# Pair and triple products with a matmul and layer norm: all products and sums on VectorE, three small pairs between packed stretches

## The edit

Every product of gathered rows and every sum moves from GpSimd to VectorE, and every store of products from GpSimd's queue to ScalarE's. PROD_AT and SUMS_AT fix the unit before which VectorE makes each; the 36 packed ones are spread in even steps from the fifth joined pair to the start of the last big one, and their gathers are issued with the pair in which they are used. The pairs (26, 30), (25, 29) and (24, 28) leave the beginning of the joined pairs; the packs are cut into four stretches of nine, and one of the three pairs stands between each two. Each of the first three stretches is drained for itself (four drains). The plain groups 34, 33 and 32 move from between the pairs into the head. The packs' ring of raw weights has 12 slots in place of 20.

```diff
--- before.py
+++ after.py
...
     bank: int
     m: int
     column: int
+    lead: int
 @dataclass
...
     loads: tuple = ()
-JOINED = [(26, 30), (25, 29), (24, 28), (20, 27), (19, 23), (18, 22), (13, 17), (12, 16), (14, 21), (11, 15),
-          (9, 10), (7, 8),
-          (6, 5), (4, 3), (2, 1), (0, -1)]
+JOINED = [(20, 27), (19, 23), (18, 22), (13, 17), (12, 16), (14, 21), (11, 15),
+          (9, 10), (7, 8), (6, 5), (4, 3), (2, 1), (0, -1)]
+BIG = len(JOINED)
+JOINED += [(26, 30), (25, 29), (24, 28)]
 CAP = 2 * CHUNKS
 LAST = 6
-RINGS = RAW - CHUNKS + 2
+RINGS = 12
+LATE_AT = {"B11": 12, "B12": 14, "B21": 16, "B22": 18}
+LATE_EXTRA = [RAW - 1]
+NORM_AT = 20
 def chunks_of(q):
...
 SMALL = [(g, 1, tiles_of(g)) for g in range(GROUPS - 1, -1, -1) if g not in ALONE]
 _alone = [(g, ALONE[g], tiles_of(g)) for g in (-1, *range(GROUPS)) if g in ALONE and ALONE[g] <= tiles_of(g)]
-BETWEEN = dict(enumerate(SMALL[5:8] + [h for h in _alone if h[1] <= CAP]))
-HEAD = SMALL[:5] + SMALL[8:] + [h for h in _alone if h[1] > CAP]
+BETWEEN = {4: h for h in _alone if h[1] <= CAP}
+HEAD = SMALL[:-2] + [h for h in _alone if h[1] > CAP]
 ALONE_GROUPS = len(HEAD)
+HEAD += SMALL[-2:]
 UNITS, LOADS, DRAINS, ADDS = [], [], [], []
 ITEM_FIRST = {}
...
     return len(UNITS) - 1
-def add_drain(unit, bank, m, column):
-    DRAINS.append(Drain(unit, bank, m, column))
+def add_drain(unit, bank, m, column, lead=2):
+    DRAINS.append(Drain(unit, bank, m, column, lead))
     _bank_drain[bank] = len(DRAINS)
...
 SUM = {}
 LAST_PAIR = {}
 PAIR_FIRST = []
-for _q, (_i, _k) in enumerate(JOINED):
+def joined_pair(_q):
+    global _regions, _t_count
+    _i, _k = JOINED[_q]
     _c = chunks_of(_q)
     _extra = min(tiles_of(_i), CAP) - 2 * _c
     SUM[_q] = D + 1 + _q
     PAIR_FIRST.append(len(UNITS))
-    _shift = 3 * (_q % 2) if _c == 2 else 0
-    if _q and chunks_of(_q - 1) > 2:
+    _shift = 3 if _c == 2 else 0
+    if 0 < _q < BIG and chunks_of(_q - 1) > 2:
         _regions = {"B11": _regions["B22"], "B12": _regions["B21"], "B21": _regions["B11"], "B22": _regions["B12"]}
-    _at = {kind: base + _shift for kind, base in _regions.items()}
+    _at = {kind: base + _shift for kind, base in _regions.items()} if _q < BIG else LATE_AT
     _load = {}
     for _kind, _g in (("B11", _i), ("B12", _k), ("B21", _i), ("B22", _k)):
         _load[_kind] = add_load(_kind, range(_at[_kind], _at[_kind] + _c), group=_g, chunks=_c)
-    _places = [CHUNKS * (n + 1) - 1 for n in range(_extra)]
+    _places = [CHUNKS * (n + 1) - 1 for n in range(_extra)] if _q < BIG else LATE_EXTRA[:_extra]
     if _extra:
         _load["E"] = add_load("E", _places, group=_i, e=2 * _c + _extra, n=_extra)
     _last = {}
...
             if _what in ("P6", "P7", "P3") and _at0 == 0:
                 UNITS[_u].bank_free = tuple(_bank_drain[b] for b in UNITS[_u].banks)
             _last[_what] = _u
-        if _q == len(JOINED) - 1:
+        if _q == BIG - 1:
             LAST_PAIR[_what] = len(UNITS)
         for _of, _done, _half, _col in (("P1", "P1", 0, _i), ("P5", "P5", 1, _k), ("P6", "P6", 0, _k),
...
         _slot_lo[_s], _slot_t[_s] = _last["P2"] + 1, _t_count
     for _s in _places:
         _slot_lo[_s] = _last["E"] + 1
+for _q in range(BIG):
+    joined_pair(_q)
     if _q in BETWEEN:
         _g, _lo, _hi = BETWEEN[_q]
-        _slots = [CHUNKS * n + 2 for n in range(_hi - _lo + 1)] if _lo == 1 else [RAW - 1]
-        plain_group(len(HEAD) + _q, _g, _lo, _hi, _slots, 4)
+        plain_group(len(HEAD) + _q, _g, _lo, _hi, [RAW - 1], 4)
 PAIR_END = len(UNITS)
+STRETCH = PACKS // (len(JOINED) - BIG + 1)
 FINAL_BANK = 0
-_final_banks = tuple(range(FINAL_BANK, FINAL_BANK + BT))
+PACK_UNIT = {}
 for _n in range(PACKS):
     _s = _n % RINGS
+    _stretch, _within = divmod(_n, STRETCH)
+    _bank = FINAL_BANK if _stretch == len(JOINED) - BIG else BT
+    PACK_UNIT[_n] = len(UNITS)
     _load0 = add_load(f"K{_n % 8}", [_s], pack=_n)
-    _u = add_unit("pack", _load0, _s, 1, pack=_n, banks=_final_banks, opens=_n == 0)
+    _u = add_unit("pack", _load0, _s, 1, pack=_n, banks=tuple(range(_bank, _bank + BT)), opens=_within == 0)
     _slot_lo[_s] = _u + 1
-PACK_UNIT = {n: PAIR_END + n for n in range(PACKS)}
+    if _within == STRETCH - 1 and _bank != FINAL_BANK:
+        for _m in range(BT):
+            add_drain(_u, _bank + _m, _m, ONE, 3)
+        joined_pair(BIG + _stretch)
 N_UNITS = len(UNITS)
-FIRST_SUMS = len(DRAINS)
 PACK_COUNT = {}
...
 CHUNK_ORDER = [1, 2, 8, 7, 3, 4, 5, 6]
 TILE_ORDER = [e for c in CHUNK_ORDER for e in ((2 * c, 2 * c - 1) if c > CHUNKS else (2 * c - 1, 2 * c))]
 S_ORDER = [c for c in CHUNK_ORDER if c <= CHUNKS]
-BUILDS = [("first", 1), ("first", 2), ("S", 1), ("K", 2), ("S", 2)] + [("T", PT - n) for n in range(4)]
-for _c in S_ORDER[2:]:
-    BUILDS += [("K", _c), ("S", _c)]
+BUILDS = [("first", 1), ("first", 2), ("K", 2), ("S", 1), ("T", PT), ("T", PT - 1), ("S", 2), ("T", PT - 2), ("T", PT - 3),
+          ("K", 3), ("S", 3), ("K", 4), ("K", 5), ("S", 4), ("S", 5), ("K", 6), ("S", 6)]
 BUILDS += [("two", n) for n in range(TWOS)]
 BUILT = {b: n + 1 for n, b in enumerate(BUILDS)}
-PACK_TIME = {9 + n: range(6 * n, 6 * n + 6) for n in range(PACKS // 6)}
-BUILD_AT = {("S", 1): 4, ("K", 2): 6, ("S", 2): 8,
-            ("T", PT): 9, ("T", PT - 1): 10, ("T", PT - 2): 11, ("T", PT - 3): 12,
-            ("K", 3): 16, ("S", 3): 18, ("K", 4): 21, ("S", 4): 23, ("K", 5): 25,
-            ("S", 5): PAIR_FIRST[1] + 4, ("K", 6): PAIR_FIRST[2] + 4, ("S", 6): PAIR_FIRST[3] + 4}
+BUILD_AT = {("K", 2): 8, ("S", 1): 9,
+            ("T", PT): 12, ("T", PT - 1): 13, ("S", 2): 13, ("T", PT - 2): 15, ("T", PT - 3): 16,
+            ("K", 3): 22, ("S", 3): 24, ("K", 4): 25, ("K", 5): 28, ("S", 4): 29,
+            ("S", 5): 33, ("K", 6): PAIR_FIRST[1] + 4, ("S", 6): PAIR_FIRST[2] + 6}
+PROD_AT = {2: 3, 3: 4, 4: 8, 5: 9, 6: 11, 7: 12, 8: 17, 9: 18, 10: 20, 11: 21, 12: 23, 13: 24, 14: 27, 15: 28}
+SUMS_AT = {5: 1, 10: 2, 20: 3, 26: 4, 30: 5, PAIR_FIRST[1] + 8: 6}
+FIRST_PACK, LAST_PACK = PAIR_FIRST[4] + 6, PAIR_FIRST[BIG - 1]
+PACK_TIME = {}
+for _k in range(PACKS):
+    PROD_AT[PT + _k] = FIRST_PACK + _k * (LAST_PACK - FIRST_PACK) // PACKS
+    PACK_TIME.setdefault(max(q for q in range(BIG) if PAIR_FIRST[q] + 6 <= PROD_AT[PT + _k]), []).append(_k)
+PRODS_BEFORE = {}
+for _f, _u in PROD_AT.items():
+    PRODS_BEFORE.setdefault(_u, []).append(_f)
+STORE_LAG = 5
 for _n in range(TWOS):
-    BUILD_AT["two", _n] = PAIR_FIRST[-1] + 11 + 2 * _n if _n < CHUNKS // 2 else PACK_UNIT[2 * _n] - 5
+    BUILD_AT["two", _n] = PAIR_FIRST[BIG - 1] + (11, 13, 19)[_n] if _n < 3 else PACK_UNIT[2 * _n] - 5
 BUILDS_BEFORE = {}
 for _b in BUILDS[SELECTED:]:
     BUILDS_BEFORE.setdefault(BUILD_AT[_b], []).append(_b)
-TWO_PLACES = [(c, at, used) for at, used in ((0, "P1"), (4, "P6"), (6, "P7"), (2, "P4")) for c in range(0, CHUNKS, 2)]
+TWO_PLACES = [(c, at, used) for at, used in ((0, "P1"), (4, "P6"), (6, "P7"), (2, "P4")) for c in (2, 4) if (c, at) != (2, 2)]
 def built_for(unit):
...
             sp.dma_start(bias, b.to_broadcast([P, OUT])).then_inc(acc_in, 16)
             for f in range(GATHER, PT):
                 gather(f)
-            for q in range(len(JOINED)):
+            for q in range(BIG):
                 for n in later_loads[q]:
                     load(n)
                 for n in PACK_TIME.get(q, ()):
...
                 load_two(d)
             d = TWO_SLOTS
             for n in range(PACKS):
+                if n % STRETCH == STRETCH // 2 and BIG + n // STRETCH < len(JOINED):
+                    for k in later_loads[BIG + n // STRETCH]:
+                        load(k)
                 while d < TWOS and BUILD_AT["two", d - TWO_SLOTS] + 4 <= PACK_UNIT[n]:
                     load_two(d)
...
                 load_two(d)
                 d += 1
...
         @block.gpsimd
         def _(pool):
+            def ones(f):
+                n = LEAD if f < PT else D - LEAD
+                if f < PT:
+                    pool.wait_ge(first_prod, SELECTED)
+                else:
+                    pool.wait_ge(prod_ready, prod_count(f - GATHER))
+                nc.gpsimd.memset(right[0:n, f % GATHER, :], 1.0).then_inc(ones_set, 1)
+            nc.gpsimd.memset(scale[:, :, ONE:ONE + 1], 1.0).then_inc(scales_ready, 1)
+            pool.wait_ge(scales_ready, 1)
+            ones(TILE_ORDER.index(PT))
+            pool.wait_ge(x_in, 16)
+            for q, (i, k) in enumerate(JOINED):
+                i, k = (ONE if g < 0 else g for g in (i, k))
+                nc.gpsimd.tensor_tensor(scale[:, :, SUM[q]:SUM[q] + 1], scale[:, :, i:i + 1], scale[:, :, k:k + 1],
+                                        ALU.add).then_inc(scales_ready, 1)
+            ones(PT)
+        @block.scalar
+        def _(act):
             def store(f):
                 s = prod_slot(f)
-                if f < SELECTED:
-                    pool.wait_ge(first_prod, f + 1)
-                else:
```

(63 more changed lines are left out.)

## The computation

```python
def _L0_rec_ref(x, W, b, gamma, beta):

    def _combo_idx(d):
        pairs = np.array(list(itertools.combinations(range(d), 2)), dtype=np.int32)
        trips = np.array(list(itertools.combinations(range(d), 3)), dtype=np.int32)
        return (pairs, trips)
    d = x.shape[1]
    pairs, trips = _combo_idx(d)
    pw = x[:, pairs[:, 0]] * x[:, pairs[:, 1]]
    tp = x[:, trips[:, 0]] * x[:, trips[:, 1]] * x[:, trips[:, 2]]
    feats = jnp.concatenate([x, pw, tp], axis=1)
    h = feats @ W + b
    mu = jnp.mean(h, axis=-1, keepdims=True)
    var = jnp.var(h, axis=-1, keepdims=True)
```

## Baseline

| What | Value |
|---|---|
| median of three runs | 891.09 us (890.01 to 891.53) |
| time of the profiled execution, its span | 890.28 us, 888.5 us |
| TensorE busy, matmuls | 861.9 us (97%), 3734 |
| VectorE busy | 744.1 us (84%) |
| ScalarE busy | 321.7 us (36%) |
| GpSimd busy | 129.4 us (15%) |
| TensorE waiting for a low half of weights from VectorE | 13.4 us in 12 waits |
| low half `w_lo`, 128x1024, on VectorE | 203 times, mean 1.29 us |
| drain `acc`, 128x512, on VectorE | 284 times, mean 0.743 us |
| matmuls that ran in 300 to 400, 400 to 500, 500 to 600 us | 443, 435, 438 |
| first product from the selection on VectorE (L847) | starts at 12.00 us, takes 0.70 us |
| VectorE busy in 140 to 160, 160 to 180 us | 18.95, 18.71 us |

### One profiled run, no edit

The page is one execution under the profiler, slowest core; times in us unless marked ns, Lnnn a source line. Parts: engine busy times, 40 slices in busy tenths (PEclk is TensorE's granted clock), DMA queues, the critical chain, the costliest instruction groups (busy, mean ns, idle before and its releaser), DMA issues.

```text
span 888.5 us, 10553 instructions
## 1 busy us (share of the span) xinstructions
PE 861.9 (97%) x3734; PEld 703.1 (79%) x3734; DVE 744.1 (84%) x832; ACT 321.7 (36%) x374; POOL 129.4 (15%) x149
## 2 busy tenths in 40 slices
PE   7799899999999999999999999999999999999996
PEld 4677687787888888888887878888888888888885
DVE  4788989988999988879899897998998988965426
ACT  3333233422333433333333333334333435445321
POOL 3746003000000000003140040500404100000000
PEclk9999999999999999999999999999999999999998
DMA  8885531350135141429492845828449271359701
GB/s 232 246 251 151 190 122 56 131 190 13 36 119 196 54 154 36 142 94 293 179 297 83 267 147 209 277 83 287 139 177 291 92 271 50 119 186 274 186 1 47
DMA packets 74686, 141.41 MB, mean 159 GB/s; under 512 B 9305, under 2 KB 9305, under 8 KB 74633
## 3 DMA queue, kind: packets, MB, share of 16 engines
q1 hardware_dynamic: 66889, 120.22, 42.5%
q0 software_dynamic: 4144, 13.57, 4.0%
q10 hardware_dynamic: 3600, 6.95, 2.6%
HBM read 126.09 MB, written 14.61 MB: 158 GB/s over the span
## 4 chain that ended last, share of the span: by engine, by line
PE 81%; DVE 10%; issue 4%; POOL 2%; DMA 1%; SPq 1%; ACT 0%; DVEq 0%; ACTq 0%; POOLq 0%
PE psum L959 27%; PE psum L961 27%; PE psum L960 27%; DVE acc L893 4%; DVE w_lo L866 3%; DVE w_raw L883 2%; DMA right<-x_t 1%; SPq L643 1%; PE psum L952 1%; DVE a_lo L859 0%; DMA w_raw<-sel 0%; ACT w_hi L826 0%; POOL sums L744 0%; POOL prod L731 0%; POOL scale L768 0%
## 5 line engine op out<-in xcount | busy, mean ns | idle before, releaser
L959 PE MATMUL psum<-w_hi,a_hi 128*128 128x512 f32 x1242 | 487.2, 392 | 15.2 <-DVE w_lo L866 13.4
L960 PE MATMUL psum<-w_lo,a_hi 128*128 128x512 f32 x1242 | 485.0, 391 | 0.0
L961 PE MATMUL psum<-w_hi,a_lo 128*128 128x512 f32 x1242 | 484.9, 390 | 0.0
L826 ACT CAST w_hi<-w_raw 128x1024 fp32r<-128x1024 f32 (+1 forms) x328 | 285.3, 888 | 505.4 <-DVE w_raw L883 279.2
L866 DVE TENSOR_TENSOR w_lo<-w_raw,w_hi 128x1024 fp32r<-128x1024 f32 (+1 forms) x328 | 353.1, 1093 | 52.6 <-ACT w_hi L826 51.6
L959 PEld LDWEIGHTS psum<-w_hi,a_hi 128*128 128x128 f32 x1242 | 234.2, 189 | 73.2 <-DVE w_lo L866 22.4
L961 PEld LDWEIGHTS psum<-w_hi,a_lo 128*128 128x128 f32 x1242 | 234.1, 188 | 49.0
L960 PEld LDWEIGHTS psum<-w_lo,a_hi 128*128 128x128 f32 x1242 | 234.1, 188 | 48.3
L893 DVE SCALAR_TENSOR_TENSOR acc<-psum,scale,acc 128x512 f32<-128x512 f32 x284 | 198.3, 743 | 68.6 <-PE psum L961 68.5
L883 DVE TENSOR_TENSOR w_raw<-w_raw 128x1024 f32<-128x1024 f32 (+1 forms) x136 | 167.4, 1231 | 0.9 <-DMA w_raw<-w 0.4
L731 POOL TENSOR_TENSOR prod<-left,right 128x512 f32<-128x512 f32 (+1 forms) x50 | 71.6, 1438 | 468.9 <-DMA right<-p_list 458.7
(11 more groups left out here) (34 smaller groups left out, 71.9 us busy)
## 6 DMA issues: line engine op xcount, KB each, us to landing
w_raw<-w SPq DMA_DIRECT2D x16, 1536.0 KB, 8.7
w_raw<-w SPq DMA_DIRECT2D x17, 768.0 KB, 5.8
w_raw<-w SPq DMA_DIRECT2D x12, 1024.0 KB, 6.5
w_raw<-w SPq DMA_DIRECT2D x8, 1280.0 KB, 7.0
w_raw<-w SPq DMA_DIRECT2D x18, 512.0 KB, 7.9
q_list<-prod POOLq DMA_DIRECT2D x35, 256.0 KB, 3.8
left<-q_list SPq DMA_DIRECT2D x9, 512.0 KB, 5.3
p_list<-prod POOLq DMA_DIRECT2D x16, 256.0 KB, 3.9
```

Source lines behind the costliest of these rows:

```text
L826: nc.scalar.copy(w_hi[0:rows, unit.ring:unit.ring + unit.width, :], w_raw[0:rows, unit.raw:unit.raw + unit.width, :]).then_inc(hi_ready, 1)
L959: nc.tensor.matmul(psum[:, bank, :], hi, wh, start=start, stop=False, skip_group_check=True)
L960: nc.tensor.matmul(psum[:, bank, :], hi, wl, start=False, stop=False, skip_group_check=True)
L961: return nc.tensor.matmul(psum[:, bank, :], lo, wh, start=False, stop=stop, skip_group_check=True)
```

## Expected

The prediction took TensorE, busy for 861.9 of 888.5 us, to bound the kernel. Gains of 4 (head), 5 (small pairs), 3 (middle) and 1 us (low halves), less 2 at changes, gave 891 - 11 = 880 us, range 869 to 893.

## Timing with the edit

The edit saved 1.3% of the run time.

The kernel after takes 878.9 us (878.8 to 879.3) against 890.6 us: ratio 0.987, interval 0.985 to 0.989. It is faster by 11.6 us.

A forecast was written before the change was run, and what follows sets the result against it.

The forecast's parts named there:

- 4 us won in the head by the absent round trips to GpSimd: In the head: 4 us gained because nothing waits any more on round trips to GpSimd.
- In the head VectorE needs about 101 us against TensorE's 95: In the head, nine tiles longer: VectorE's work takes about 101 us, TensorE's 95.
- 5 us at the small pairs: At the three small pairs, moved to where VectorE is half idle (20.9 of 40 us): 5 us gained.
- 2 us lost at the changes between packs and pairs: At the six changes between packed stretches and pairs: 2 us lost.
- 3 us in the middle, 1 by shorter low halves: 3 us gained in the middle; 1 us more from low halves shorter than 1.29 us without GpSimd's work beside VectorE.
- Late gathers stop VectorE, 896 us: Rival: late gathers stop low halves behind them in VectorE; with late packed weights, 16 us lost against 11 won; slower 0.20.
- The weights' matmuls begin some 16 us in: At the kernel's start: the weights' matmuls estimated to begin some 16 us in, the first product ready at 12.7 us.
- the floor: Whole kernel: least time at TensorE's undisturbed rate, with its start and end, 866 to 868 us; about 20 us lost above it.

## Afterwards

### Why the prediction was right in time and wrong in its reasons

**The main cause.** Two parts of the change made the kernel 11.6 us faster, and a third worked against them. First, the order and place of the head's work. With every product, sum and store left on GpSimd in its old order, the new layout took 889.5 us; with nothing but the order of GpSimd's queue changed to the new one it took 881.9 us. That is 7.5 us. In the first 120 us TensorE waited 8.8 us for low halves with the old order, 6.6 of them at once, and 0.4 us with the new one; over the first 100 us the granted clock was 0.97 and 1.00. In the old order, products for which ScalarE waits stood behind a sum that itself waited for VectorE, behind stores and behind sixteen small sums; ScalarE works in order, so the high and low halves of the weights stopped too. On the old kernel alone, moving just those sixteen sums behind four products and their stores gave 3.2 us. Second, the packed products off GpSimd. With only those 36 put back there the kernel took 882.7 us against 878.9, that is 3.8 us; from all on GpSimd in the new order (881.9 us) to packed products on VectorE and all stores in ScalarE's queue (875.0 us) it was 7.0 us, which holds the stores and a clock fall too. Against them, the head's products and sums on VectorE cost 3.9 us: left on GpSimd in the new order the kernel took 875.0 us.

| Step, from one measured kernel to the next | us | difference |
|---|---|---|
| kernel before | 890.8 | |
| new layout, products on GpSimd in the old order | 889.5 | -1.3 |
| new order in GpSimd's queue | 881.9 | -7.5 |
| packed products to VectorE, all stores to ScalarE's queue | 875.0 | -7.0 |
| head's products and sums to VectorE (the kernel after) | 878.9 | +3.9 |

The medians come from different sessions, in which the kernel before took 890.5 to 891.0 us, and the run at 881.9 us has executions from 880.0 to 883.2, so 1 or 2 us can pass from the 7.5 to the 7.0 or back. The steps depend on each other: the new layout puts the low half that GpSimd's sum waits for later, so the old order hurts more in it than it did in the kernel before. And the third step holds a clock fall, which isn't a third cause but follows on the waits there: with all on GpSimd in the new order the granted clock was 0.98 from 300 to 400 us, which is about 2 us.

**"4 us won in the head by the absent round trips to GpSimd": failed.** The lead at matmul 400 is 10.6 us, and it doesn't come from leaving GpSimd. With the whole work on GpSimd, but in the new order, matmul 400 comes at 105.0 us, before the 108.4 us of the kernel after; the kernel before has 119.0. With everything on GpSimd in the old order it comes at 114.6, so 4.4 us of the lead come with the new layout alone, and most of those are lost again later. An engine that waits for another was read as a price of the other engine, while it was one of the order in its queue. About 1.7 us of the 10.6 are the clock, which in the kernel before fell to a mean of 0.64 for 4 us and 0.93 for the next 4.

**"In the head VectorE needs about 101 us against TensorE's 95": right in direction, but not drawn into the sum.** At 90 to 105 us VectorE was busy for 14.97 of 15 us and TensorE ran 52 matmuls; with the head's products on GpSimd it ran 62. The sum should have had a loss here, and it measured 3.9 us.

**"5 us at the small pairs" and "2 us lost at the changes between packs and pairs": 3 us in all were forecast, 1.2 to 2.1 measured.** With the pairs put back in front and the packs in one stretch the kernel took 881.0 us, which holds both terms: 2.1 us by the medians, 1.2 by the ratios, within the noise of the two. In the trace the pairs in front cost 4.5 us between matmul 428 and 716, near the 5, and the changes 3.0 us between 3200 and 3500, where 2 were forecast.

**"3 us in the middle, 1 by shorter low halves": right in direction, one mechanism counted as two, and its place missed.** The lead grew by 2.5 us between matmul 1800 and 2400. But it grew by 2.3 to 2.5 us there in each kernel of the new layout, with the packed products on GpSimd too, so there it comes with the new places of the work and not with the engine. What the engine costs shows earlier: with only the 36 packed products on GpSimd the kernel took 3.8 us longer, in four waits of TensorE for low halves between 263 and 348 us (0.60, 0.81, 1.32 and 0.92 us), and in none from 350 to 700 us. The waits follow on longer instructions of VectorE: with the 36 on GpSimd, the 203 large low halves averaged 1.273 us against 1.220, the 116 large differences 1.294 against 1.220, the 124 small low halves 0.717 against 0.686, together 10.8 + 8.6 + 3.8 = 23 us, and they freed VectorE of 36 times 0.685, 25 us. So GpSimd freed VectorE of nothing (it was busy for 752.7 us without these products and for 750.5 with them), and it delayed it just where it was full: VectorE was busy for 19.9 of 20 us at 290 to 310 us. The Trainium skill, SBUF — State Buffer, Who interferes with whom, says that a VectorE instruction with two inputs in SBUF contends with a GpSimd instruction that reads SBUF. By the same section of the Trainium skill one with at most one input in SBUF does not, outside the modes that use both ports. By that, low halves must stretch and drains, which read PSUM and `acc`, must not; the trace agrees: a low half took 1.78 us against 0.69 beside a GpSimd product, two drains 0.70 us each.

**"Late gathers stop VectorE, 896 us": did not come.** VectorE waited 0.4 us in all for rows of the list of products. It stood 4.0 us before the head's first gathered product, at 19.06 us, with a low half behind it, as this rival said; the profile puts that wait down to the load of the bias, and TensorE didn't stop. With six packed products close together VectorE waited 8.1 us for stores and gathers, and even that moved the time by no more than can be measured.

**"The weights' matmuls begin some 16 us in": wrong, without weight in the sum.** The product at 12.00 us is the second of the two from the selection; the first starts at 8.59 us, and TensorE begins on the weights at 11.27 us. The first dozen matmuls come every 0.43 us instead of 0.23, so by my estimate the floor is some 2 us lower than the forecast had it, and as much more was lost on the way.

The forecast of 880 us met 878.9 by luck, since its errors cancelled. By the leads of the trace the time before matmul 400 gave 10.6 us where 4 were counted, 400 to 1200 gave 1.7 where the small pairs were to give 5, 1200 to 3200 gave 2.0 where 3 + 1 were counted, and the changes between packs and pairs took 3.0 where 2 were counted: 11.3 us against 11. The 3.9 us that VectorE's fullness cost lie unseen within the 10.6.

**Open.** The 1.3 us that the new layout gains in the old order mixes the longer head, the later places and the pairs, and was not taken apart. Of the 7.0 us between all work on GpSimd and only the head's, 3.8 are shown for the packed products; how the rest divides between the stores in GpSimd's queue and the waits and the clock fall beside them wasn't tried. 36 idle multiplies on GpSimd, beside a VectorE that was busier (763.9 us), stretched its large low halves to 1.248 us without costing time, real packed products to 1.273 us at 3.8 us. The real ones ran three and four in a row at 294 and 338 us, where VectorE was full; the idle ones ran one by one there, and idle bursts of three fell at other times. That the place makes the difference fits the traces, but idle bursts at those two places weren't tried.

### What to carry to other kernels

When one engine waits for another, look first at what stands ahead in the other's queue before moving the work: reordering was worth 7.5 us here, and the move of the head's work itself cost 3.9 us. Place work by which engine is full at that moment: GpSimd was the better place in the head, where VectorE is full and drains PSUM for 38 of its 85 busy us between 15 and 110 us, and the worse one in the middle, where VectorE spends over 200 of its 276 busy us between 290 and 600 us on low halves and differences, with two inputs in SBUF. A small average stretch can cost where the two engines meet a full moment and nothing elsewhere, so look for the waits and not for the mean. Test the parts of a bundled change one by one, even when the whole met its forecast.

### What the runs showed of the hardware

GpSimd's work beside VectorE costs VectorE very different amounts, and what VectorE runs meanwhile fits the difference. The 36 packed products, 66 us of GpSimd's time, stretched VectorE's instructions by 23 us, 0.64 us each. The head's 14 products and 24 small sums, 43 us of GpSimd's time, stretched the 124 small low halves from 0.686 to 0.716 us, 3.7 us in all, the large ones (1.221 us) and the drains (0.747 us) not at all.
